# Embedding gathers paced by layer 1's products, and field rows stored from two buffers by ScalarE's queue

**Trace summary.** The page is one execution under the profiler, slowest core; times in us unless marked ns, Lnnn a source line. Parts: engine busy times, 40 slices in busy tenths (PEclk is TensorE's granted clock), DMA queues, the critical chain, the costliest instruction groups (busy, mean ns, idle before and its releaser), DMA issues.

```text
span 1311.6 us, 15136 instructions
## 1 busy us (share of the span) xinstructions
PE 1234.3 (94%) x5692; PEld 439.0 (33%) x5692; DVE 1159.4 (88%) x539; ACT 502.1 (38%) x726; POOL 644.3 (49%) x675
## 2 busy tenths in 40 slices
PE   0389999999999999999999999999999999999998
PEld 0133333333333333333333333333333333333364
DVE  2169999999999999899999989899999989999994
ACT  0243444333444343344344334434433443433421
POOL 6777765545455654445665444565545443110201
PEclk9999999999999999999999999999999999999998
DMA  5499988787988777778888988778787878767740
GB/s 115 108 255 246 238 233 246 220 241 223 244 236 238 222 214 226 203 228 233 234 236 229 213 231 217 229 222 235 216 241 223 241 209 231 226 201 222 229 130 1
DMA packets 74247, 281.53 MB, mean 215 GB/s; under 512 B 29943, under 2 KB 38810, under 8 KB 41374
## 3 DMA queue, kind: packets, MB, share of 16 engines
q1 hardware_dynamic: 57508, 275.35, 73.5%
q0 software_dynamic: 16384, 4.23, 3.5%
q10 hardware_dynamic: 282, 0.99, 0.3%
HBM read 276.28 MB, written 4.20 MB: 214 GB/s over the span
## 4 chain that ended last, share of the span: by engine, by line
PE 81%; DVE 6%; ACT 4%; issue 4%; POOL 2%; DMA 2%; SPq 0%; ACTq 0%
PE accs L585 59%; PE acc L565 9%; DVE prod L516 6%; PE wide L555 5%; ACT sq L359 3%; POOL emb L243 2%; PE exch L596 2%; PE exch L605 2%; PE wide L547 2%; DMA x_rows<-x3f 1%; ACT xp L384 1%; ACT parts L341 1%; DVE parts L506 1%; PE accs L581 1%; DMA kept<-x_rows 0%
## 5 line engine op out<-in xcount | busy, mean ns | idle before, releaser
L516 DVE TENSOR_TENSOR prod<-kept,xp 128x2048 f32<-128x2048 f32 x512 | 1135.3, 2284 | 99.5 <-ACT xp L384 44.5
L585 PE MATMUL accs<-prod,w2s 128*64 128x512 f32 x2016 | 946.6, 598 | 8.7 <-DVE prod L516 8.7
L585 PE MATMUL accs<-prod,w1s 128*64 128x512 f32 x2016 | 935.4, 597 | 0.0
L243 POOL DMA_INDIRECT emb<-in_tbl,idx x512 | 484.9, 947 | 153.1 <-issue 144.8
L585 PEld LDWEIGHTS accs<-prod,w1s 128*64 128x64 f32 x2016 | 259.9, 136 | 456.2 <-issue 441.9
L585 PEld LDWEIGHTS accs<-prod,w2s 128*64 128x64 f32 x2016 | 255.7, 136 | 63.0 <-issue 31.8
L359 ACT ACTIVATE sq<-wide 128x1024 f32<-128x1024 f32 x160 | 163.9, 1024 | 275.0 <-PE acc L565 243.8
L272 POOL TENSOR_TENSOR x3f<-x3f 64x512 f32<-64x512 f32 x31 | 39.5, 1273 | 417.8 <-ACT x3f L401 417.8
L565 PE MATMUL acc<-sq,u 128*64 128x512 f32 x640 | 171.9, 599 | 0.2 <-ACT sq L359 0.2
L384 ACT ACTIVATE xp<-accs 64x512 f32<-64x512 f32 (+1 forms) x130 | 73.1, 562 | 53.0 <-PE accs L585 32.2
L555 PE MATMUL wide<-x,sums 64*128 64x512 f32 x320 | 81.1, 503 | 12.0 <-ACT sq L359 11.2
(11 more groups left out here) (53 smaller groups left out, 320.1 us busy)
## 6 DMA issues: line engine op xcount, KB each, us to landing
kept<-x_rows SPq DMA_DIRECT2D x256, 512.0 KB, 4.3
kept<-x_rows SPq DMA_DIRECT2D x512, 256.0 KB, 5.1
emb<-in_tbl,idx POOLq DMA_INDIRECT x512
x_rows<-x3f SPq DMA_DIRECT2D x32, 128.0 KB
prod<-in_w_all ACTq DMA_DIRECT2D x1, 512.0 KB, 6.6
w1s<-in_L_rec_W SPq DMA_DIRECT2D x4, 128.0 KB, 3.7
w2s<-in_L_rec_W SPq DMA_DIRECT2D x4, 128.0 KB, 3.8
wt<-in_W_top SPq DMA_DIRECT2D x1, 512.0 KB
```

Source lines behind the costliest of these rows:

```text
L243: pool.indirect_dma_start(emb[t % 2][:, m, :], None, tables[m], bass.IndirectOffsetOnAxis(ap=idx[:, t, m:m + 1].bitcast(U32), axis=0)).the ...
L516: nc.vector.tensor_tensor(prod[layer][:, q % BUFS[layer], :, :], kept[:, q % KEPT, :, :], xp[layer][:, :].unsqueeze(1).to_broadcast([128, ...
L585: last = mm(accs[64 * (layer - 1):64 * layer, s % 2, :], wk[layer][:, t, :], prod[layer][:, q % BUFS[layer], i, :], start=t == 0, stop=t = ...
```

**Starting point.**

| what | value |
|---|---|
| median of 3 runs | 1314.07 us |
| profiled execution: its time | 1313.4 us |
| profiled execution: its span | 1311.6 us |
| TensorE (PE) busy | 1234.3 us, 94% |
| VectorE (DVE) busy | 1159.4 us, 88% |
| GpSimd (POOL) busy | 644.3 us, 49% |
| ScalarE (ACT) busy | 502.1 us, 38% |
| DMA, busy share by 16 engines: row reads and stores / gathers | 73.5% / 3.5% |
| waits of VectorE for kept rows | 6.0 us in 4 waits, all before 110 us |
| idle of VectorE before products, ended by ScalarE's xp of line 384 | 44.5 us in 32 waits |

**Computes.**

```python
e = jnp.stack([tbl_0[ids[:, 0]], ..., tbl_31[ids[:, 31]]], axis=1)      # (2048, 32, 16)
xk = e; outs = []
for W in (W0, W1, W2):                        # (32, 32, 64), (32, 64, 64), (32, 64, 64)
    xk = relu(einsum('bmd,bhd,mhk->bkd', e, xk, W))
    outs.append(sum(xk, axis=2))
h = concatenate([*outs, dense_ctx], axis=1)   # (2048, 208)
y = relu(relu(h @ W_top1 + b_top1) @ W_top2 + b_top2) @ W_top3
```

**Modification.** GpSimd's gathers of the second tile are issued in four eights, each behind a step of the start. From unit 7 on, four gathers are issued per unit, later two, each group behind layer 1's product n; the additions of the sums are placed by unit as well. The field rows get two buffers, and from the second pair on ScalarE's queue issues the store behind the first square; the reads stay with SyncE.

```diff
-        fields = x3f[96:128, 0:2, :]
+        fields = [x3f[96:128, 2 * i:2 * i + 2, :] for i in range(2)]
...
-            store_fields(0)
+            sp.wait_ge(s_fields0, 1)
+            sp.wait_ge(s_first0, 1)
+            sp.dma_start(x0_rows[0].rearrange("j m n -> m j n"), fields[0]).then_inc(s_stored[0], 16)
             for n in range(UNITS):
-
-                if n == 8 or (n % 8 == 6 and 6 < n and n // 8 + 1 < PAIRS):
-                    store_fields((n + 2) // 8)
                 if n % 8 == 0:
-                    sp.wait_ge(s_stored, 16 * (n // 8 + 1))
+                    p = n // 8
+                    sp.wait_ge(s_stored[p % 2], 16 * (p // 2 + 1))
                 keep_rows(n)
...
             pool.wait_ge(s_ids, 16)
-            gather(1, 0, M)
-            for s in range(BLOCKS + 1):
-
-                t, quarter = (s + 2) // 4, (s + 2) % 4
-                if t + 2 < BT:
-                    if s == 0:
-                        gather(2, 0, M // 2)
-                    gather(t + 2, quarter * M // 4, (quarter + 1) * M // 4)
-                if s < BLOCKS and s % 2:
-                    z12_pair(s // 2)
-                if s < BLOCKS and s % 4 == 3:
-                    z12_fold(s // 4)
-                if s > 0 and (s - 1) % 2 and s < BLOCKS:
-                    z3_pair((s - 1) // 2)
-                if s > 0 and (s - 1) % 4 == 3 and s < BLOCKS:
-                    z3_fold((s - 1) // 4)
+
+            for k, (ready, count) in enumerate(((s_wide, 1), (s_x[1], 1), (s_prod[1], 2), (s_prod[1], 4))):
+                pool.wait_ge(ready, count)
+                gather(1, k * M // 4, (k + 1) * M // 4)
+
+            done = 0
+            for n in range(7, LAST):
+                due = min(4 * (n - 6), M + 2 * (n - 7), M * (BT - 2))
+                if due > done:
+                    pool.wait_ge(s_prod[1], n)
+                for k in range(done, due):
+                    gather(2 + k // M, k % M, k % M + 1)
+                done = max(due, done)
+                if n % 8 == 2 and n >= 10:
+                    z12_pair(n // 8 - 1)
+                if n % 16 == 2 and n >= 18:
+                    z12_fold(n // 16 - 1)
+                if n % 8 == 7 and n >= 15 and n // 8 - 1 < PAIRS - 1:
+                    z3_pair(n // 8 - 1)
+                if n % 16 == 7 and n >= 23 and n // 16 - 1 < BT - 1:
+                    z3_fold(n // 16 - 1)
             z3_last_but_one()
...
                 elif t == 0:
-                    act.wait_ge(s_stored, 16 * p)
-                    nc.scalar.copy(fields, wide[0:M, :, :])
+                    if p >= 2:
+                        act.wait_ge(s_stored[p % 2], 16 * (p // 2))
+                    nc.scalar.copy(fields[p % 2], wide[0:M, :, :]).then_inc(s_fields, 1)
                 nc.scalar.activation(sq[k % 2][:, :, :], wide[:, :, :], ACT.Square).then_inc(s_took, 1)
+                if t == 0 and p:
+
+                    act.wait_ge(s_fields, p)
+                    act.dma_start(x0_rows[p].rearrange("j m n -> m j n"), fields[p % 2])\
+                        .then_inc(s_stored[p % 2], 16)
```

More of the change, by code:

```diff
@@ L152, in tower @@
         s_l0 = sem("l0_tile_done")
-        s_stored = sem("fields_stored")
+        s_fields = sem("fields_copied")
+        s_stored = [sem(f"fields_stored{i}") for i in range(2)]
         s_kept = [sem(f"rows_kept{i}") for i in range(KEPT)]
@@ L191, in _ @@
                          allow_slow_non_contiguous=True).then_inc(s_wtop, 16)
[L193 to L200, removed]
             def keep_rows(n):
@@ L353, in square @@
                 if t == 0 and p == 0:
-                    nc.scalar.copy(fields[:, 0, :], wide[0:M, 0, :]).then_inc(s_first0, 1)
+                    nc.scalar.copy(fields[0][:, 0, :], wide[0:M, 0, :]).then_inc(s_first0, 1)
                     act.wait_ge(s_fields0, 1)
                 elif t == 0:
-                    act.wait_ge(s_stored, 16 * p)
-                    nc.scalar.copy(fields, wide[0:M, :, :])
+                    if p >= 2:
+                        act.wait_ge(s_stored[p % 2], 16 * (p // 2))
+                    nc.scalar.copy(fields[p % 2], wide[0:M, :, :]).then_inc(s_fields, 1)
                 nc.scalar.activation(sq[k % 2][:, :, :], wide[:, :, :], ACT.Square).then_inc(s_took, 1)
+                if t == 0 and p:
+                    act.wait_ge(s_fields, p)
+                    act.dma_start(x0_rows[p].rearrange("j m n -> m j n"), fields[p % 2])\
+                        .then_inc(s_stored[p % 2], 16)
             def take_x1(s):
@@ L522, in _ @@
             dve.wait_ge(s_wide, 2)
-            nc.vector.tensor_copy(fields[:, 1, :], wide[0:M, 1, :]).then_inc(s_fields0, 1)
+            nc.vector.tensor_copy(fields[0][:, 1, :], wide[0:M, 1, :]).then_inc(s_fields0, 1)
             for n in range(LAST):
```

**After the run.** New time over old: 1.0055, so slower.

The change made the kernel slower: 1320.49 us median of 11 runs (1318.32 to 1325.69), against 1314.07 us (11 runs) before. The ratio is 1.0055, with a 95% interval of 1.0039 to 1.0071, so about 7 us; the two medians by themselves differ by 6.4 us. The forecast was 1321.5 us, 1316 to 1327.

A forecast was written before the change was run, and what follows sets the result against it. It took TensorE to set the pace past the start, and the start to hang on the second tile's copy waiting for gathers. Delay of 6.5 to 8 us plus 0 to 2 us clock, summed as +7.5: 1321.5 us, range 1316 to 1327.

The forecast's parts named there:

- The main cause: At the start: gathers issued later delay ScalarE's second-tile copy, xp and first layer 2 product by 6.5 to 8 us, unrecovered.
- Steady stretch: From 110 to 1240 us: TensorE sets the pace, no engine waits for gathers or field stores; 0, a few tenths either way.
- The gain of 9 us: Steady stretch: thinner gathers free queues, 9 of some 13 us TensorE idle return, near 1312.5 us; faster given 0.06.
- When the last gather would be issued: Second tile, at the start: 24 gathers run from 62.2 us, the last issued at 91.0, which is 8.0 us later.
- ScalarE's order as the link: At the start: ScalarE copies the second tile ahead of layer 1's first output, so late gathers delay xp and product.
- How long a gather takes to land: Second tile's last gather: lands 3.5 to 5 us after issue, against 5.1 before, because the queues are emptier.
- The early store "is off this path": At the start: storing block 1's fields earlier does not touch the path through gathers, copy and product; no time given it.
- TensorE's clock: At the start: after 7 us idle TensorE may run some matmuls at 1.2 GHz, costing 0 to 2 us.
- the sum: Whole kernel: start delay and clock together +7.5 us, giving 1321.5 us; slower given 0.83.

The follow-up runs named there:

- half of the waits: Changed kernel with the second eight of the second tile's gathers allowed as early as the first eight; ratio 1.0041 (1.0026 to 1.0055), median 1319.52 us.

**Why the prediction was right in its main cause, and wrong on the store and the queues.**

**The main cause, measured.** The second tile's gathers were made to wait for steps of the start. ScalarE copies that tile ahead of the first layer 1 output that feeds layer 2, so the first layer 2 product came 6.77 us later (97.49 instead of 90.72 us), and the two engines that set the pace could not make it up. The kernel took 0.55% longer (ratio 1.0055, interval 1.0039 to 1.0071). With only the four waits put into the old kernel the ratio was 1.0056 (1.0034 to 1.0077), so they are enough for the whole loss. With the waits taken out of the changed kernel 1.0024 was left, so they account for about 0.3% on top of the rest. The delay once made is never recovered. Against the kernel before, the first layer 2 product and the last layer 3 output of the profiled executions came late by 6.77 and 6.84 us with the change, 11.18 and 11.15 with the waits alone, 3.01 and 3.05 without the waits, 3.58 and 3.63 with the stores alone. One execution is a rough measure of a kernel, though: by their ratios the waits alone cost 7.4 us and not 11.

**Steady stretch: no gain, no loss.** I argued that TensorE sets the pace there and that nothing waits for gathers or stores. Over 1,130 us TensorE was busy 1116.55 us before and 1116.52 after, and the offset of 6.8 us at 97 us was still 6.8 at 1300. Right. The gain of 9 us that I held possible, from queues freed by thinner gathers, did not come.

**When the last gather would be issued.** I reckoned 24 gathers of 1.25 us each behind the first xp: 91.0 us. It was 90.24 us, since the xp (layer 1's input, whose readiness frees the second eight) came a little earlier. Right.

**ScalarE's order as the link.** I said that the second tile's copy holds the xp for layer 2, which ScalarE makes next. With the copy moved behind it and all waits kept, this xp ran at 85.18 instead of 95.99 us and the ratio fell to 1.0013 (0.9998 to 1.0028). Shown.

**How long a gather takes to land.** I said 3.5 to 5 us, as the queues would be emptier. The change gave 4.7, but the figure held by luck: I had put the early store at nothing, and with the waits alone, without that store, it took 7.7. The first tile's last gather, with no row reads in flight, took 2.3 us from issue (42.96) to copy (45.22). Issued among row reads that go on, it took 8.3 us with the waits undone, 8.3 with the copy moved back, 8.5 with the stores alone and 8.6 with half of the waits. It took 5.1 before and 4.7 after, where the row reads stopped shortly after the issue (DMA share 0.15 at 86 to 88 us and at 92 to 94 us). With the reads of unit 8 held back but late in that execution it took 7.45. So an earlier issue need not be an earlier landing: with the second eight gathers freed together with the first, the issue was 3.2 us earlier than in the changed kernel, and the landing at 95.61 us no earlier than its 94.92, in one execution of each. The Trainium skill, page "DMA: Bandwidth & Descriptors", section "Queues, rings and completion order", says that each DMA engine takes turns between the queues that have work for it, a packet at a time; 2.3 us alone against 8.3 to 8.6 us under row reads agrees with that.

**The early store "is off this path": this step failed.** The two buffers and the stores from ScalarE's queue, put alone into the old kernel, made it 0.20% slower (1.0009 to 1.0031). Before, the store of the second pair's field rows sat behind 24 row reads on SyncE's queue and landed at 87.8 us, and the reads of units 8 and 9, the first of the second pair of blocks, had to wait for it. In that gap the DMA share was 0.15, and the gathers landed. The early store closes the gap (0.97), and the copy that waits for the gathers began 3.6 us later (91.73 instead of 88.14). In the changed kernel without the waits (1.0024), holding those reads back until the gathers had landed took the loss away (0.9996, 0.9984 to 1.0007); the paced gathers from unit 7 on were still in it, so they cost nothing that can be measured. This is a second way for the same wait to grow. It was not seen to add to the first: the waits alone cost 1.0056 and both together 1.0055, though the intervals leave room for 0.2%. With the waits, the last gathers are issued so late that the gap is over: with the waits alone, the reads of units 8 and 9 ran into them (share 1.05 at 90 to 92 us), and the landing was at 99.33 us in that execution; with the early store those reads were nearly done by then (0.15 at 92 to 94 us), and it was at 94.92. That these two effects cancel in the time is read from one profiled execution each, and is not settled by the timed runs.

**TensorE's clock.** I allowed 0 to 2 us for matmuls at 1.2 GHz after the idle, from no row of the trace. The clock did fall, from 92 us on, and it cost nothing: the offset was 6.77 us ahead of those matmuls and 6.84 at the end. My terms, 6.5 to 8 us of delay and 0 to 2 us of clock, have their middle at 8.25 us; I took 7.5, for which I gave no reason. The ratio gives 7.2 and the medians 6.4, so the sum is right in size, with one term that held by luck and another at nothing.

**What to carry to other kernels.**

Transfers that a later stage needs at one fixed moment should be issued as early as the engine can, unless a trace shows that they hold something up: spreading them saved nothing here, since nothing waited for their bandwidth, and cost 0.55% through one copy in an in-order queue. Ask of each small transfer what bulk traffic shares the DMA engines when it lands, for a "wasteful" pause in the bulk stream may be what lets it through; removing that pause alone cost 0.2%. Where a late copy stands ahead of urgent work on an in-order engine, moving it behind that work repairs most of it (1.0013, 0.9998 to 1.0028, with all waits kept).

**What the runs showed of the hardware that I had not expected.**

TensorE stood still from 90.0 us to 99.8 us after the change, and its granted clock fell to half, 1.2 GHz (0.52 at 92 to 94 us, 0.50 from there to 100). Two stretches of the changed kernel; the third column from the end is the granted clock:

```profile
90.00:100.00 10.00, 0.17 (x2) 0.17 (x4) 2.51 (x2) 3.23 (x7) 4.71 (x5) 0.60 0.23 50
100.00:110.00 10.00, 10.00 (x33) 2.93 (x34) 10.00 (x6) 1.73 (x3) 5.32 (x6) 0.71 0.73 212
```

At a mean granted clock of 0.71 it needed the whole 10 us for 33 matmuls, yet VectorE, which set the pace there, ran its 15 products in 33.05 us (33.06 before), so nothing was lost. At the end of the kernel the same level does cost. The stretch from the last layer 3 output to the last copy, with the same 68 matmuls, and in it 32 of them by themselves, before, then after:

```profile
1299.45:1310.05 10.60, 7.15 (x68) 5.85 (x68) 0.98 (x3) 2.34 (x6) 0.00 (x0) 0.68 0.01 2
1304.73 3.68 PE L605 MATMUL wide<-h,wt 128*64 128x128 f32 x32 [0.69 <-ACT h L422]
```

```profile
1306.29:1314.27 7.98, 4.54 (x68) 3.75 (x68) 0.98 (x3) 2.34 (x6) 0.00 (x0) 1.00 0.01 2
1310.95 1.97 PE L608 MATMUL wide<-h,wt 128*64 128x128 f32 x32 [0.69 <-ACT h L425]
```

The clock was 0.68 in one execution and 1.00 in the other. The same matmuls kept TensorE busy 7.15 and 4.54 us, and from the one start to the other it was 10.34 and 7.73 us. In the eight kernels profiled here, one execution each, this stretch took 7.7 us twice (the change, and the stores alone), 9.3 once and 10.2 to 10.7 five times. That it changes between executions of one kernel is likely but not shown, and neither is that the change has no part in it. It is why two profiled spans should not be subtracted when effects of some microseconds are in question. The Trainium skill, page "TensorE: Matmul & The Clock Gate", section "Part 1: The HAM clock gate (the "warmup" mystery)", describes the half rate as what follows idleness; the fall in the long idle that began at 90 us agrees.
